# Two-layer graph network on one core: histogram loops written out, and the lowest part of a three-part split moved from VectorE to GpSimd

## The chip, the cores and the metric

One Trainium2 chip, one of its cores. The metric is the device time of one execution in microseconds, as the median of several runs. Times inside an execution come from one profiled execution.

## What is computed

The reference runs two graph layers over 6250 nodes with 64 features and 206250 edges that are sorted by `dst`. Each is preceded by a layer norm and a relu, and its result is added to the nodes. The change touches the first layer alone:

```python
head = entity_emb[edge_index[0]]          # edge_index = (src, dst)
tail = entity_emb[edge_index[1]]
rel = relation_emb[edge_type]
att_scores = jax.nn.sigmoid(jnp.concatenate([head, rel], axis=-1) @ att_w + att_b)
neighbor_emb = att_scores * tail
aggr_emb = jax.ops.segment_sum(neighbor_emb, edge_index[0], num_segments=N_ENTITIES)
return jnp.tanh(aggr_emb @ W_w.T + W_b)
```

The sum runs over `src`, while the edges come sorted by `dst`. The second layer is an attention over the same edges, with a softmax per `src`.

## The kernel before

Edges lie on 128 partitions in 62 chunks (`CHUNKS`) of 128 x 26 edges (`T = 26`), two chunks being a pair (`PAIRS = 31`). The kernel is a row of stages, each a block of its own with a barrier behind it:

- `front` loads the indices and makes a histogram of `src`: how many edges each node has. VectorE makes two one-hot tiles for each chunk (`onehots`, lines 496 and 497: the low seven bits into `lo_hot`, the rest into `hi_hot`), and TensorE multiplies them, 26 matmuls a chunk, into `counts` (line 357). Tiles have two buffers. The pairs are run by hardware loops, `pairs` (line 224), cut into pieces by other work at `STEP_A` to `STEP_D`: means, spans, bases, and at `STEP_C` a set of transposes on TensorE (line 380). VectorE waits on `s_counted` before it overwrites a buffer (line 429).
- `sort` finds for each edge its place in the order of `src` and its gated feature row, and GpSimd scatters the records to memory (line 625).
- `relation_layer` reads the records in the order of `src` and sums the 64 features of each node. SyncE loads a chunk's records (line 965). On VectorE, for each chunk in `split`: `rel` is the edge's node less the block's base (line 1070); `lo` is its one-hot, 128 x 26 columns (line 1074); the feature, in fp32, is cut into three bf16 parts. ScalarE copies the highest to `high` (line 1043), VectorE makes the remainder `rest` in fp32 (line 1076), whose upper half is the middle part, and from it the lowest part `low` (line 1080). TensorE adds all three with 78 matmuls a chunk into `acc` (line 1015); before each pair it loads the column addresses of the blocks into registers (line 1019). All tiles have two buffers, and VectorE waits on `s_used` for TensorE to give one back (line 1069). After the 62 chunks come four (`SECONDS`) of 24 columns with rows that straddle two blocks; GpSimd gathers those with 48 indirect DMAs (line 977), issued from the start of the stage. `either` (line 946) reads a flag and chooses between two branches; in this data the sorted one (`slow` is false) runs, and GpSimd does nothing further in it.
- `relation_nodes`, `attention_layer` and `attention_nodes` follow. Of these the change takes one semaphore out: the index list of the attention's first gather (`k.idx0`) was awaited by GpSimd at line 1404.

Of the kernel before, what the change touches and what calls it, by code (L numbers as in the profile page):

```python
# [173 lines left out]
def front(k):  # L174
# [3 lines left out]
    with ExitStack() as ctx:  # L178
        tile, bank, sem = helpers(k, ctx)
        src_i, dst_i, typ_i, tmp_i = (tile(n, [P, NT], I32) for n in ("src_i", "dst_i", "typ_i", "tmp_i"))  # L180
        iota_i = tile("iota_i", [P, P], I32)
# [22 lines left out]
        turned = [tile(f"turned{a}", [P, COLS, P], BF16) for a in range(3)]  # L204
# [19 lines left out]
        def pairs(eng, body, first, end):  # L224

            with eng.Fori(first, end) as i:
                body(i)

        with nc.Block() as block:
# [122 lines left out]
            def _(pe):  # L352
                def body(i):
                    for b in range(2):
                        pe.wait_ge(s_hot, 4 * i + 2 * b + 2)
# [6 lines left out]
                pairs(pe, body, 0, STEP_A)  # L362
# [4 lines left out]
                pairs(pe, body, STEP_A + 1, STEP_B)  # L367
# [5 lines left out]
                pairs(pe, body, STEP_B + 1, STEP_C)  # L373
# [8 lines left out]
                pairs(pe, body, STEP_C + 1, PAIRS)  # L382
# [8 lines left out]
            def _(dve):  # L391
# [42 lines left out]
                pairs(dve, body, 1, STEP_A)  # L434
# [12 lines left out]
                pairs(dve, body, STEP_A, STEP_B)  # L447
# [7 lines left out]
                pairs(dve, body, STEP_B, STEP_C)  # L455
# [8 lines left out]
                pairs(dve, body, STEP_C, STEP_D)  # L464
# [10 lines left out]
                pairs(dve, body, STEP_D, PAIRS)  # L475
# [444 lines left out]
def relation_layer(k):  # L920


    nc = k.nc
    with ExitStack() as ctx:
        tile, bank, sem = helpers(k, ctx)
        rec = [tile(f"rec_r{b}", [P, T, REC]) for b in range(2)]
# [3 lines left out]
        rel = [tile(f"rel{b}", [P, T], BF16) for b in range(2)]  # L930
        lo = [tile(f"lo_r{b}", [P, P, T], BF16) for b in range(2)]
        high = [tile(f"high{b}", [P, T, D], BF16) for b in range(2)]
        rest = [tile(f"rest_r{b}", [P, T, D]) for b in range(2)]
        low = [tile(f"low{b}", [P, T, D], BF16) for b in range(2)]
        acc = ctx.enter_context(nc.psum_tensor("acc", [P, 7 * 512], F32))
        zeros = tile("zeros_r", [1, 512], BF16)
        s_zero, s_second, s_idx, s_got, s_in, s_high, s_rest, s_split, s_used, s_all, s_dve, s_passed, s_ends = (
            sem(n + "_r") for n in ("s_zero", "s_second", "s_idx", "s_got", "s_in", "s_high", "s_rest", "s_split", "s_used",
                                    "s_all", "s_dve", "s_passed", "s_ends"))
        s_rec = [sem(f"s_rec_r{b}") for b in range(2)]  # L940
# [13 lines left out]
        def second_rows(m):  # L954

            return second[:, m * S2:(m + 1) * S2, :].rearrange("p s (e c) -> p (s e) c", e=SUPER)

        with nc.Block() as block:
            @block.sync
            def _(sp):  # L960
                def body(i):
                    for b in range(2):
                        wait(sp, s_rest, 2 * i + b - 1)
                        for e in range(SUPER):
                            sp.dma_start(rec[b][:].rearrange("p (s e) c -> p s e c", e=SUPER)[:, :, e, DST:REC],
                                         records_v[bass.ds(i * 2 + b, 1), :, :, e, DST:REC].rearrange("n p s c -> (n p) s c")).then_inc(s_rec[b], 16)
# [8 lines left out]
            def _(pool):  # L975
                for h in range(SECOND):
# [27 lines left out]
            def _(pe):  # L1004
# [4 lines left out]
                def add(n, b, tiles, to):  # L1009
                    pe.wait_ge(s_high, n + 1)  # L1010
                    pe.wait_ge(s_split, n + 1)
# [6 lines left out]
                def body(i):  # L1018
# [9 lines left out]
                    for b in range(2):  # L1028
                        add(2 * i + b, b, T, lambda j: bass.ds(block_at(b * TS + j), D))
# [3 lines left out]
                for m in range(SECONDS):  # L1033
                    add(CHUNKS + m, m % 2, tiles2, lambda j: slice((m * S2 + j + 1) * D, (m * S2 + j + 2) * D))
# [4 lines left out]
            def _(act):  # L1039
                def copy(n, b, of, tiles):  # L1040
                    act.wait_ge(s_in, n + 1)
                    wait(act, s_used, n - 1)
                    nc.scalar.copy(high[b][:, 0:tiles, :], of[:, :, H0:REC]).then_inc(s_high, 1)

                def body(i):
                    for b in range(2):
                        copy(2 * i + b, b, rec[b][:], T)

                each(body)
                for m in range(SECONDS):  # L1050
                    copy(CHUNKS + m, m % 2, second_rows(m), tiles2)
                act.wait_ge(s_all, 1)
                for j in range(4):
                    nc.scalar.copy(k.sums[:, j * 8:(j + 1) * 8, :], acc[:, j * 512:(j + 1) * 512].rearrange("p (h d) -> p h d", d=D)).then_inc(s_passed, 1)

            @block.vector
            def _(dve):
                v = nc.vector
                c = Chain(dve, s_dve, 2 * 2)
                v.memset(zeros[:], 0.0).then_inc(s_zero, 1)  # L1060

                def split(n, b, of, base, tiles, slow, arrived):
                    arrived()
                    if slow:
                        wait(dve, s_got, SCATTERED * n if not isinstance(n, int) or n <= CHUNKS else SCATTERED * CHUNKS + 16 * tiles2 * (n - CHUNKS))
                        v.tensor_copy(idx[:, 0:tiles], of[:, :, DST]).then_inc(s_idx, 1)
                        dve.wait_ge(s_got, SCATTERED * (n + 1) if not isinstance(n, int) or n < CHUNKS else SCATTERED * CHUNKS + 16 * tiles2 * (n - CHUNKS + 1))
                        c.then(v.tensor_tensor(of[:, :, H0:REC], got[:, 0:tiles, :], bc(of[:, :, GATE], 2, D), ALU.mult))
                    wait(dve, s_used, n - 1)
                    c.mark(v.tensor_tensor(rel[b][:, 0:tiles].rearrange("p (s e) -> p s e", e=SUPER), of[:, :, SRC].rearrange("p (s e) -> p s e", e=SUPER),  # L1070
                                           bc(base, 2, SUPER), ALU.subtract))
                    c.wait()
                    dve.sem_inc(s_in, 1)
                    c.mark(v.tensor_tensor(lo[b][:, :, 0:tiles], k.iota_b[:, :, 0:tiles], bc(rel[b][:, 0:tiles], 1, P), ALU.is_equal))
                    dve.wait_ge(s_high, n + 1)
                    v.tensor_tensor(rest[b][:, 0:tiles, :], of[:, :, H0:REC], high[b][:, 0:tiles, :], ALU.subtract).then_inc(s_rest, 1)
                    dve.wait_ge(s_rest, n + 1)
                    mid = rest[b][:].rearrange("p t d -> p (t d)").bitcast(BF16).rearrange("p (t d e) -> p t d e", d=D, e=2)
                    c.wait()
                    v.tensor_tensor(low[b][:, 0:tiles, :], rest[b][:, 0:tiles, :], mid[:, 0:tiles, :, 1], ALU.subtract).then_inc(s_split, 1)  # L1080

                def way(slow):
                    c.per_turn = 6 if slow else 4
# [943 lines left out]
```

## Time and profile before

| | us |
|---|---|
| median of 3 runs | 4949.2 |
| lowest and highest | 4949.07, 4949.41 |
| profiled execution | 4949.68 |
| span from its first to its last instruction | 4948.0 |
| VectorE busy | 3843.8 (78%) |
| GpSimd busy | 3258.7 (66%) |
| TensorE matmuls busy | 2697.9 (55%) |
| ScalarE busy | 2601.6 (53%) |

In the profile PE is TensorE, PEld its weight loads, DVE VectorE, ACT ScalarE, POOL GpSimd, SP SyncE. The busy shares are means over stages with different limits, so they have to be read stage by stage. Matmuls are pipelined, so the distance of two starts tells more than the length of one.

### The profile page before, as it was taken

To read this page: it belongs to the slowest core of one execution; us is meant where nothing else is said; L and a number is where in the kernel's file an instruction comes from. 1 tells how busy PE (TensorE), PEld (TensorE's weight loads), DVE (VectorE), ACT (ScalarE), POOL (GpSimd) and SP (SyncE) were. 2 spreads that over 40 slices of the span, in tenths; PEclk is the share of its full clock that TensorE was granted. 3 is DMA by queue.
4 is the path that set the end of the run, shared out by engine and by line. 5 is a ranking of instruction groups with operands and counts; after the bars stand their busy time and mean duration, and the time that the engine had idled before them with its cause. 6 is when DMAs were issued, how large, how long until landed. Compare 5 with 4: busy or idle time off the path is not lost. (4 is left out here: it accounts for less than half of the span.)

```text
span 4948.0 us, 70654 instructions
## 1 busy us (share of the span) xinstructions
PE 2697.9 (55%) x21110; PEld 1687.3 (34%) x21110; DVE 3843.8 (78%) x9123; ACT 2601.6 (53%) x5276; POOL 3258.7 (66%) x3388
## 2 busy tenths in 40 slices
PE   7777766676667666762988433333333333333333
PEld 7644444444444444442888211111111111111113
DVE  8999988898888888883998367666676666766664
ACT  4166666566656665661222455555555555555552
POOL 0057777777777777777300677777777777777774
PEclk9555555555555555555776655555555555555556
DMA  5222222222222222224875544444444444444431
GB/s 59 65 80 88 88 87 81 85 88 87 84 81 88 87 84 81 88 72 98 175 154 103 111 119 118 127 127 128 117 119 128 128 128 119 121 123 127 128 94 36
DMA packets 691470, 507.85 MB, mean 103 GB/s; under 512 B 588445, under 2 KB 605213, under 8 KB 691108
## 3 DMA queue, kind: packets, MB, share of 16 engines
q1 hardware_dynamic: 573012, 246.99, 20.9%
q0 software_dynamic: 108736, 196.93, 13.2%
q10 hardware_dynamic: 9360, 59.56, 3.0%
q8 instruction: 171, 2.80, 0.2%
q14 instruction: 191, 1.56, 0.1%
HBM read 289.96 MB, written 213.26 MB: 102 GB/s over the span
## 5 line engine op out<-in xcount | busy, mean ns | idle before, releaser
L625 POOL DMA_INDIRECT records<-rec,place x1612 | 1550.9, 962 | 747.9 <-issue 465.9
L1409 POOL DMA_INDIRECT got_a<-kv_table,idx_a x1612 | 1525.0, 946 | 496.2 <-issue 489.2
L861 DVE SCALAR_TENSOR_TENSOR same_before<-p_src,src_f,before 128x128 bf16<-128x128 f32 x1612 | 775.0, 536 | 0.0
L1575 DVE TENSOR_TENSOR prod<-got_a,wide 128x1664 f32<-128x1664 f32 x62 | 117.1, 1888 | 586.3 <-DMA got_a<-kv_table,idx_a 586.3
L668 PE MATMUL p_src<-fields,select 3*128 3x512 bf16 x434 | 248.3, 572 | 561.9 <-DVE same_before L861 561.4
L1430 PE MATMUL p_z<-attr_t,w_t 128*128 128x512 f32 x248 | 219.0, 987 | 603.6 <-ACT soft L1474 603.6
L1434 PE MATMUL p_a<-relu,w_t 128*128 128x512 f32 x248 | 228.9, 1027 | 503.4 <-DVE relu L1559 315.6
L643 PE MATMUL p_look<-table_low,lo_hot_t 128*128 128x98 bf16 x1612 | 410.2, 281 | 0.0
L643 PE MATMUL p_look<-table_rest,lo_hot_t 128*128 128x98 bf16 x1612 | 409.7, 280 | 0.0
L643 PE MATMUL p_look<-table,lo_hot_t 128*128 128x98 bf16 x1612 | 402.3, 278 | 0.0
L731 ACT ACTIVATE h_gated<-p_h,gate_s 128x64 f32<-128x64 f32 x1586 | 372.3, 315 | 40.7 <-ACT gate_s L725 1.7
L725 ACT ACTIVATE gate_s<-logit 128x4 f32<-128x4 f32 x434 | 88.0, 203 | 549.3 <-DVE logit L821 549.3
L1015 PE MATMUL acc<-high,lo_r 128*128 128x64 bf16 x1708 | 345.9, 246 | 48.8 <-DVE low L1080 46.0
L712 ACT ACTIVATE lo_away<-p_lo,minus_number 128x512 bf16<-128x512 f32 x434 | 285.5, 658 | 123.2 <-PE p_lo L666 116.8
L653 PE MATMUL p_h<-window,dst_hot 128*128 128x64 bf16 x4836 | 345.5, 243 | 0.0
L1015 PE MATMUL acc<-rest_r,lo_r 128*128 128x64 bf16 x1708 | 344.7, 246 | 0.0
L1015 PE MATMUL acc<-low,lo_r 128*128 128x64 bf16 x1708 | 344.6, 245 | 0.0
L1015 PEld LDWEIGHTS acc<-high,lo_r 128*128 128x128 bf16 x1708 | 291.5, 171 | 57.2 <-issue 57.0
L653 PEld LDWEIGHTS p_h<-window,dst_hot 128*128 128x128 bf16 x4836 | 309.0, 134 | 0.0
L851 DVE TENSOR_SCALAR dst_hot<-p_dst,number 128x512 bf16<-128x512 f32 x434 | 306.6, 707 | 2.3 <-issue 1.8
L715 ACT ACTIVATE lo_hot_t<-lo_away,ones 128x512 bf16<-128x512 bf16 x434 | 299.9, 691 | 14.3
L668 PEld LDWEIGHTS p_src<-fields,select 3*128 3x128 bf16 x434 | 43.0, 99 | 766.9 <-DVE same_before L861 766.9
(372 smaller groups left out, 8183.4 us busy)
## 6 DMA issues: line engine op xcount, KB each, us to landing
sums<-packed_a ACTq DMA_DIRECT2D x62, 936.0 KB, 3.8
q_starts<-zero_q SPq DMA_DIRECT2D x62, 884.0 KB
rec_r<-records SPq DMA_DIRECT2D x124, 442.0 KB, 5.2
qin<-q_starts SPq DMA_DIRECT2D x62, 884.0 KB, 6.8
attr_a<-records SPq DMA_DIRECT2D x62, 442.0 KB, 4.9
records<-rec,place POOLq DMA_INDIRECT x1612
got_a<-kv_table,idx_a POOLq DMA_INDIRECT x1612
stage<-in_edge_attr SPq DMA_DIRECT2D x61, 416.0 KB, 3.8
```

The costliest lines, as they stand in the source:

```text
L625: nc.gpsimd.indirect_dma_start(k.records, bass.IndirectOffsetOnAxis(ap=place[b][:, t:t + 1], axis=0), rec[b][:, t, :], None).then_inc(s_se ...
L643: last = nc.tensor.matmul(p_look[qb][:, j * 2 * HI:(j + 1) * 2 * HI], lo_hot_t[qb][:, j * P:(j + 1) * P], part, start=(e == 0), stop=(e == 2))
L653: last = nc.tensor.matmul(p_h[qb][:, j * D:(j + 1) * D], dst_hot[qb][:, j * P:(j + 1) * P], part, start=(e == 0), stop=(e == 2))
L668: nc.tensor.matmul(p_src[:, 0:m * P], k.select[:, NODE, :], rows, start=True, stop=True).then_inc(s_src, 1)
L712: nc.scalar.activation(lo_away[qb][:, 0:m * P], p_lo[:, 0:m * P], ACT.Abs, bias=k.minus_number[:]).then_inc(s_lo_away, 1)
L715: nc.scalar.activation(lo_hot_t[qb][:, 0:m * P], lo_away[qb][:, 0:m * P], ACT.Relu, bias=k.ones[:, 0:1], scale=-1.0).then_inc(s_lo_hot, 1)
L731: last = nc.scalar.activation(to, p_h[qb][:, j * D:(j + 1) * D], ACT.Copy, scale=gate[b][:, t:t + 1])
L851: v.tensor_scalar(dst_hot[qb][:, 0:m * P], p_dst[:, 0:m * P], k.number[:], None, ALU.is_equal).then_inc(s_dst_hot, 1)
L861: last = v.scalar_tensor_tensor(same_before[:, first:first + j + 1, :].rearrange("p g e -> p (g e)"), p_src[:, 0:(j + 1) * P], k.src_f[:, ...
L1015: last = nc.tensor.matmul(acc[:, to(t // SUPER)], lo[b][:, :, t], part, start=False, stop=True, skip_group_check=True)
L1409: nc.gpsimd.indirect_dma_start(got[b][:, t, :], None, k.kv_table, bass.IndirectOffsetOnAxis(ap=idx[b][:, t:t + 1], axis=0)).then_inc(s_got ...
L1434: nc.tensor.matmul(p_a[:, 0:c1 - c0], k.w2_t[:], relu[:, c0:c1], start=True, stop=True).then_inc(s_net, 1)
```

## The change

In `front` the hardware loops become Python loops, so every instruction stands in the program, and the two one-hot tiles get a third buffer; one `turned` tile moves into the place of `tmp_i`.

In `relation_layer` all chunk tiles get a third buffer (`B = 3`). VectorE's order becomes: `rel` of the next chunk, one-hots of this chunk, lowest part of this chunk (up to chunk 15), remainder of the next chunk. From chunk 16 on (`FIRST_BY_GPSIMD`), straddling chunks included, GpSimd makes the lowest part, once it has issued its 48 gathers, which now stand inside the branches. `s_split` is one semaphore per buffer. The wait for the records' buffer goes by the one-hots (`s_lo`) instead of the remainder (`s_rest`). The record tiles hold only the columns that are loaded.

```diff
+        k.lo_hot.append(tile("lo_hot2", [P, P, T], BF16))
+        k.hi_hot.append(tile("hi_hot2", [P, HI, T], BF16))
...
-        def pairs(eng, body, first, end):
-
-            with eng.Fori(first, end) as i:
+        def pairs(body, first, end):
+
+            for i in range(first, end):
                 body(i)
...
-                    for b in range(2):
-                        wait(dve, s_counted, 2 * i + b - 1)
-                        onehots(k, hot, bass.ds(i * 2 * T + b * T, T), b)
+                    for n in (2 * i, 2 * i + 1):
+                        wait(dve, s_counted, n - 2)
+                        onehots(k, hot, bass.ds(n * T, T), n % 3)
...
+    B, FIRST_BY_GPSIMD = 3, 16
...
+        def lowest(eng, b, tiles):
+
+            mid = rest[b][:].rearrange("p t d -> p (t d)").bitcast(BF16).rearrange("p (t d e) -> p t d e", d=D, e=2)
+            return eng.tensor_tensor(low[b][:, 0:tiles, :], rest[b][:, 0:tiles, :], mid[:, 0:tiles, :, 1], ALU.subtract)
...
-                    for b in range(2):
-                        wait(sp, s_rest, 2 * i + b - 1)
+                    for n in (2 * i, 2 * i + 1):
+                        wait(sp, s_lo, n - B + 1)
...
                 def way(slow):
+                    for h in range(SECOND):
+                        straddling(h)
                     if not slow:
-                        pool.sem_inc(k.s_passed, 1)
+                        for n in range(FIRST_BY_GPSIMD, CHUNKS + SECONDS):
+                            pool.wait_ge(s_lo, n + 1)
+                            lowest(nc.gpsimd, n % B, T if n < CHUNKS else tiles2).then_inc(s_split[n % B], 1)
                         return
...
                     pe.wait_ge(s_high, n + 1)
-                    pe.wait_ge(s_split, n + 1)
+                    pe.wait_ge(s_split[b], n // B + 1)
...
+                def entered(n):
+                    of, base, tiles = place(n)
+                    arrived(n)
+                    wait(dve, s_lo, n - B + 1)
+                    relative(n, of, base, tiles).then_inc(s_in, 1)
...
+                    entered(0)
+                    remainder(0, rec[0][:], T)
+                    for n in range(CHUNKS + SECONDS):
+                        tiles = place(n)[2]
+                        more = n + 1 < CHUNKS + SECONDS
+                        if more:
+                            entered(n + 1)
+                        dve.wait_ge(s_in, n + 1)
+                        wait(dve, s_used, n - B + 1)
+                        one_hots(n, tiles).then_inc(s_lo, 1)
+                        if not by_gpsimd(n):
+                            dve.wait_ge(s_lo, n + 1)
+                            lowest(v, n % B, tiles).then_inc(s_split[n % B], 1)
+                        if more:
+                            wait(dve, s_used, n + 1 - B + 1)
+                            remainder(n + 1, place(n + 1)[0], place(n + 1)[2])
...
-                nc.vector.tensor_copy(k.idx0[:], k.attr0[:, :, DST]).then_inc(k.s_idx0, 1)
+                c.then(nc.vector.tensor_copy(k.idx0[:], k.attr0[:, :, DST]))
...
-                        if n == 0:
-                            pool.wait_ge(k.s_idx0, 1)
```

`relative`, `one_hots` and `remainder` are the three instructions of lines 1070, 1074 and 1076 under names of their own; `remainder` waits for ScalarE's copy (`s_high`). `by_gpsimd(n)` is `n >= FIRST_BY_GPSIMD`. ScalarE's copy into `high` is as before, with its buffer by `n % B`.

## Rows read from the trace of the kernel before

**Rows 1.** Table by windows: stretch, length, busy time of each engine (instructions), clock, DMA.
```profile
0.00:214.40 214.40, 164.98 (x1665) 153.33 (x1665) 193.79 (x188) 55.39 (x259) 2.38 (x13) 0.76 0.43 55
...
2306.50:2716.30 409.80, 358.08 (x5131) 348.24 (x5131) 379.61 (x268) 105.94 (x70) 76.80 (x48) 0.69 0.74 151
```
**Rows 2.** Timeline of VectorE, one chunk of the first layer: start, length, instruction.
```profile
2638.14 0.20 DVE L1070 TENSOR_TENSOR rel<-rec_r,base 128x26 bf16<-128x26 f32 x1
2638.49 1.89 DVE L1074 TENSOR_TENSOR lo_r<-iota_b,rel 128x3328 bf16<-128x3328 bf16 x1
2640.30 1.89 DVE L1076 TENSOR_TENSOR rest_r<-rec_r,high 128x1664 f32<-128x1664 f32 x1
2642.22 1.89 DVE L1080 TENSOR_TENSOR low<-rest_r 128x1664 bf16<-128x1664 f32 x1
2644.10 0.20 DVE L1070 TENSOR_TENSOR rel<-rec_r,base 128x26 bf16<-128x26 f32 x1
```
**Rows 3.** Line 1070: ns min/median/max, first and last start; who ended its waits.
```profile
L1070 DVE TENSOR_TENSOR rel<-rec_r,base x62: 189/198/207, 2313.5 to 2680.4; 128x26 bf16<-128x26 f32 x62
...
  PE acc L1015: 4.6, 17
```
**Rows 4.** Table by windows, line 1015 alone: PE busy, PEld busy, clock, DMA.
```profile
2638.55:2643.85 5.30, 5.24 (x78) 5.25 (x78) 0.65 0.75 142
2643.85:2644.70 0.85, 0.14 (x3) 0.03 (x1) 1.00 1.20 269
```
**Rows 5.** Timeline of TensorE where one chunk's matmuls follow another's directly.
```profile
2692.00 0.25 PE L1015 MATMUL acc<-low,lo_r 128*128 128x64 bf16 x1
2692.24 0.25 PE L1015 MATMUL acc<-high,lo_r 128*128 128x64 bf16 x1
```
**Rows 6.** Timeline of VectorE in the histogram, a pair and its end.
```profile
171.75 0.82 DVE L497 TENSOR_TENSOR hi_hot<-iota_b,hi_b 128x1274 bf16<-128x1274 bf16 x1
172.48 1.88 DVE L496 TENSOR_TENSOR lo_hot<-iota_b,lo_b 128x3328 bf16<-128x3328 bf16 x1
174.28 0.82 DVE L497 TENSOR_TENSOR hi_hot<-iota_b,hi_b 128x1274 bf16<-128x1274 bf16 x1
175.33 1.89 DVE L496 TENSOR_TENSOR lo_hot<-iota_b,lo_b 128x3328 bf16<-128x3328 bf16 x1 [0.24 <-PE counts L357]
```
**Rows 7.** Waits in the histogram: us in total, times, longest.
```profile
DVE lo_hot L496 <- PE counts L357: 10.4, 26, 3.9
```
**Rows 8.** Timeline of VectorE around the longest of these waits.
```profile
103.38 0.82 DVE L497 TENSOR_TENSOR hi_hot<-iota_b,hi_b 128x1274 bf16<-128x1274 bf16 x1
108.08 1.89 DVE L496 TENSOR_TENSOR lo_hot<-iota_b,lo_b 128x3328 bf16<-128x3328 bf16 x1 [3.89 <-PE counts L357]
```
**Rows 9.** Table by windows in the histogram, all engines, columns as in rows 1.
```profile
20.00:30.00 10.00, 9.39 (x98) 8.80 (x98) 9.56 (x8) 9.28 (x78) 0.00 (x0) 1.00 1.32 118
...
170.00:180.00 10.00, 9.41 (x100) 8.82 (x99) 9.76 (x8) 0.00 (x0) 0.00 (x0) 0.50 0.18 26
```
**Rows 10.** Line 965, the loads of records.
```profile
DMA to landing us min/median/max: 3.7/5.2/9.9
```
**Rows 11.** GpSimd's gathers: all by line 977, then two of its timeline.
```profile
L977 POOL DMA_INDIRECT second<-records,idx x48: 942/1619/2257, 2307.3 to 2396.8; - x48
...
2335.01 1.50 POOL L977 DMA_INDIRECT second<-records,idx  x1 [0.30 <-issue]
2336.80 1.62 POOL L977 DMA_INDIRECT second<-records,idx  x1 [0.30 <-issue]
```
**Rows 12.** Timeline of VectorE over the same two gathers.
```profile
2333.80 1.88 DVE L1076 TENSOR_TENSOR rest_r<-rec_r,high 128x1664 f32<-128x1664 f32 x1
2335.72 1.89 DVE L1080 TENSOR_TENSOR low<-rest_r 128x1664 bf16<-128x1664 f32 x1
```
**Rows 13.** Timeline of GpSimd at the start of the run.
```profile
1.12 0.12 POOL L338 IOTA number_i<- 128x1 int32 x1
...
1.70 0.29 POOL L342 TENSOR_SCALAR_AFFINE_SELECT ident<-ident 128x128 f32<-128x128 f32 x1 [0.16 <-POOL less L340]
```

More of the change, by code:

```diff
@@ L923, in relation_layer @@
     nc = k.nc
+    B, FIRST_BY_GPSIMD = 3, 16
     with ExitStack() as ctx:
         tile, bank, sem = helpers(k, ctx)
-        rec = [tile(f"rec_r{b}", [P, T, REC]) for b in range(2)]
+        rec = [tile(f"rec_r{b}", [P, T, REC - DST]) for b in range(B)]
         second = tile("second", [P, SECOND, SUPER * REC])
@@ L929, in relation_layer @@
         got = tile("got_r", [P, T, D])
[L930 to L934, printed above, removed]
+        rel = [tile(f"rel{b}", [P, T], BF16) for b in range(B)]
+        lo = [tile(f"lo_r{b}", [P, P, T], BF16) for b in range(B)]
+        high = [tile(f"high{b}", [P, T, D], BF16) for b in range(B)]
+        rest = [tile(f"rest_r{b}", [P, T, D]) for b in range(B)]
+        low = [tile(f"low{b}", [P, T, D], BF16) for b in range(B)]
         acc = ctx.enter_context(nc.psum_tensor("acc", [P, 7 * 512], F32))
         zeros = tile("zeros_r", [1, 512], BF16)
[L937 to L940, printed above, removed]
+        s_zero, s_second, s_idx, s_got, s_in, s_high, s_lo, s_used, s_all, s_dve, s_ends = (
+            sem(n + "_r") for n in ("s_zero", "s_second", "s_idx", "s_got", "s_in", "s_high", "s_lo", "s_used",
+                                    "s_all", "s_dve", "s_ends"))
+        s_rec, s_split = ([sem(f"{n}{b}") for b in range(B)] for n in ("s_rec_r", "s_split_r"))
         records_v = k.records.rearrange("(n s p e) c -> n p s e c", s=TS, p=P, e=SUPER)
@@ L975, in _, with straddling @@
             def _(pool):
-                for h in range(SECOND):
+                def straddling(h):
                     nc.gpsimd.indirect_dma_start(
@@ L1058, in _ @@
                 v = nc.vector
-                c = Chain(dve, s_dve, 2 * 2)
+                c = Chain(dve, s_dve)
                 v.memset(zeros[:], 0.0).then_inc(s_zero, 1)
-                def split(n, b, of, base, tiles, slow, arrived):
-                    arrived()
-                    if slow:
[L1065 to L1080, printed above, removed]
@@ L1082, in way, with relative @@
-                def way(slow):
-                    c.per_turn = 6 if slow else 4
-                    c.fewer = 0
-                    def body(i):
-                        c.begin(i)
-                        for b in range(2):
-                            n = 2 * i + b
-                            split(n, b, rec[b][:], k.base1[:, bass.ds(n * TS, TS)], T, slow, lambda: dve.wait_ge(s_rec[b], 16 * SUPER * (i + 1)))
-                        c.end()
-                    each(body)
-                    c.turn, c.n = PAIRS, 0
-                    for m in range(SECONDS):
-                        split(CHUNKS + m, m % 2, second_rows(m), k.base2[:, 1 + m * S2:1 + (m + 1) * S2], tiles2, slow,
-                              lambda: dve.wait_ge(s_second, 16 * SECOND))
+                def relative(n, of, base, tiles):
+                    return v.tensor_tensor(rel[n % B][:, 0:tiles].rearrange("p (s e) -> p s e", e=SUPER), of[:, :, SRC - DST].rearrange("p (s e) -> p s e", e=SUPER),
+                                           bc(base, 2, SUPER), ALU.subtract)
@@ new lines, in one_hots, with remainder, arrived @@
+                def one_hots(n, tiles):
+                    return v.tensor_tensor(lo[n % B][:, :, 0:tiles], k.iota_b[:, :, 0:tiles], bc(rel[n % B][:, 0:tiles], 1, P), ALU.is_equal)
+                def remainder(n, of, tiles):
+                    dve.wait_ge(s_high, n + 1)
+                    v.tensor_tensor(rest[n % B][:, 0:tiles, :], of[:, :, H0 - DST:REC - DST], high[n % B][:, 0:tiles, :], ALU.subtract)
+                def arrived(n):
+                    if n < CHUNKS:
+                        dve.wait_ge(s_rec[n % B], 16 * SUPER * (n // B + 1))
+                    else:
+                        dve.wait_ge(s_second, 16 * SECOND)
@@ new lines, in entered, with way @@
+                def entered(n):
+                    of, base, tiles = place(n)
+                    arrived(n)
+                    wait(dve, s_lo, n - B + 1)
+                    relative(n, of, base, tiles).then_inc(s_in, 1)
+                def way(slow):
+                    if slow:
+                        for n in range(CHUNKS + SECONDS):
+                            unsorted(n)
+                        return
+                    entered(0)
+                    remainder(0, rec[0][:], T)
+                    for n in range(CHUNKS + SECONDS):
+                        tiles = place(n)[2]
+                        more = n + 1 < CHUNKS + SECONDS
+                        if more:
+                            entered(n + 1)
+                        dve.wait_ge(s_in, n + 1)
+                        wait(dve, s_used, n - B + 1)
+                        one_hots(n, tiles).then_inc(s_lo, 1)
+                        if not by_gpsimd(n):
+                            dve.wait_ge(s_lo, n + 1)
+                            lowest(v, n % B, tiles).then_inc(s_split[n % B], 1)
+                        if more:
+                            wait(dve, s_used, n + 1 - B + 1)
+                            remainder(n + 1, place(n + 1)[0], place(n + 1)[2])
```

70 lines of the change are left out of this document (43 added, 27 removed).

## The prediction, made before the change was run

> **What bounds the kernel now.** I first cut the run into its stages with the table by windows. Only two of them are touched: the histogram stage, 214.4 us, and the first layer, 409.8 us of the span of 4948.0 [rows 1]. In both the reader should see VectorE busy nine tenths of the time, and in the first layer TensorE nearly as busy (358.1 us against 379.6); GpSimd works 76.8 us there. All else in the 4948 us is issued by the same lines with the same waits, so a gain or loss in these two stages passes to the end undiluted: the stages follow one another behind a barrier.
>
> Then I read the first layer's VectorE in order of time. One chunk is four instructions: rel 0.20, one-hots 1.89, fp32 remainder 1.89, lowest part 1.89 us [rows 2]. Their starts lie 0.35, 1.81, 1.92 and 1.88 us apart: back to back an instruction starts 0.08 before its predecessor has ended, and where it has to wait for that one's result it starts 0.03 to 0.15 behind it. That is 5.96 us here, and 6.015 over 61 chunks, (2680.4 - 2313.5) / 61, since VectorE also waits now and then for TensorE to give back one of two buffers, 4.6 us in 17 times [rows 3]. The four chunks of straddling rows are 24 columns wide for 26, by proportion 4 x 6.015 x 12/13 = 22.2 us. The loop now costs 62 x 6.015 + 22.2 = 395.1 us.
>
> TensorE is close behind: a chunk's 78 matmuls take 5.24 us, and at the end of a pair of chunks 0.85 us pass in which only the last of them drain and the next pair's addresses are loaded [rows 4]. Between the two chunks of a pair, when nothing is awaited, two starts lie 0.24 apart where 5.24 / 78 = 0.067 is usual, so 0.17 is lost [rows 4, 5]. TensorE's own floor is therefore (2 x 5.24 + 0.85 + 0.17) / 2 = 5.75 us a chunk. Taking work from VectorE can gain at most 0.27 us a chunk.
>
> **The change part by part.**
>
> Histogram loops, three buffers. Within a pair VectorE goes from one chunk to the next 1.80 + 0.73 us after it; at the end of a pair the step from hi to lo is 1.05 instead of 0.73 [rows 6], with 0.24 of it put down to TensorE and the rest to loop and sequencer. There are 26 such waits with 10.4 us in all [rows 7], of which the longest is 3.89 [rows 8] and one more 0.8; the other 24 are the pair ends (10.4 - 3.89 - 24 x 0.24 = 0.8). Written out and with a third buffer VectorE needs chunk n-3 back, not n-2: 24 x 0.32 = 7.7 us go, and the 0.9 goes. The long one comes from TensorE's transposes, some 4 us. With one more chunk of lead it shrinks: the step from hi to the next lo is 4.70 there instead of 0.73, so 3.97 are lost, and one chunk of 2.54 less 0.24 of hand-over, 2.3, are won back. Sum 7.7 + 0.9 + 2.3 = 10.9. What is late next is VectorE itself: TensorE's matmuls come at 9.39 / 98 = 0.096 us, 2.49 a chunk, under VectorE's 2.54, and at 9.41 / 100 where the granted clock is 0.50 instead of 1.00 [rows 9], so the clock decides nothing here. Writing the loops out adds instructions to be fetched; the first layer, written out already, issues a weight load with its matmul every 0.067 us [rows 4], faster than the 0.096 needed, so I cost that at nothing. Bounds: 0 if something else holds the loop, 12.6 if every wait goes. I take 10.9.
>
> First layer, chunks 0 to 15. VectorE now does rel(n+1), one-hots(n), lowest(n), remainder(n+1). The wait behind rel is covered by having rel a step ahead; one wait stays, in front of the lowest part. That is 0.12 + 1.92 + 1.81 + 1.81 = 5.66 us, just under TensorE's 5.75, which the third buffer lets run freely. So 16 x 5.75 = 92 us instead of 96. ScalarE's copy starts a step earlier relative to its user and stays hidden under one-hots and lowest. Loads: SyncE's queue waits for one-hots(n-3) instead of remainder(n-2), about 9 us before their use instead of 8; they land in 5.2 us, at worst 9.9 [rows 10]. Cost nothing; if that cover went, a few us once.
>
> The 48 gathers of straddling rows now stand behind GpSimd's read of the flag, and the lowest parts stand behind the gathers on GpSimd's queue. The last gather starts at 2396.8 [rows 11], and chunk 16's one-hots are due near 2313.5 + 16 x 5.75 + 2 = 2407, so they do not meet; being late would cost its few us once. That semaphores and one index wait are dropped is worth under 0.2 us: a barrier stands at the same place.
>
> First layer, chunk 16 on. VectorE drops the lowest part, GpSimd does it when one-hots(n) is done, while VectorE goes on with remainder(n+1). The question is whether two engines can do this at the same time. The gathers answer one half. The shortest, those before VectorE's loop began, take 0.94 us [rows 11]. Under the loop one started at 2335.01 in the middle of the remainder (2333.80 to 2335.68) and ended 0.83 us after that was over; the next began in the lowest part (2335.72 to 2337.61) and ended 0.81 after that [rows 11, 12]. The some 42 of the 48 that lie in the loop go by VectorE's rhythm, three to a chunk, so that the median of all is 1.62 us. So while VectorE subtracts two tensors of SBUF, GpSimd's reading of SBUF stands still, also in the fp32 subtraction, not in the bf16 one-hots alone. No row shows the other direction, because a gather reads only 128 numbers; I take it as exclusion both ways, held for an instruction.
>
> The Trainium skill (SBUF — State Buffer, Who interferes with whom) says that a VectorE instruction with two SBUF inputs contends with a GpSimd instruction that reads SBUF and that the one that comes second is blocked outright. The half that the trace shows agrees; by that page VectorE is held up as well, and the sum below stands.
>
> GpSimd's time for 1664 elements isn't in the trace. Nearest are its select of 128x128 at 0.29 and an iota of one element a row at 0.12 [rows 13]: 0.17 / 127 = 1.34 ns an element, so 0.12 + 1664 x 1.34 ns = 2.4 us with one input, and with two inputs read one after the other 0.12 + 2 x 2.23 = 4.6. Between them I take the middle, 3.5, an estimate. The Trainium skill (GPSIMD Engine Reference, Elementwise — side-by-side cycle accounting) has 4497 ns for 2048 fp32 elements, by proportion 3.65 here, and by that the sum would come to 5011.
>
> A chunk then costs rel 0.12, one-hots 1.81, remainder 1.89 to its end, the lowest part 3.5, and 0.1 for handing over: 7.42 us. Behind GpSimd's instruction are queued rel(n+2) on VectorE, and behind that everything; TensorE waits for both. Loop: 92 + 46 x 7.42 + 4 x 7.42 x 12/13 = 460.7 us against 395.1, that is +65.6. With -10.9 of the histogram: +54.7. The profiled execution took 4949.68 us, 1.7 more than its span, and the median of the runs is 4949.2, so I count from that: **5004 us**. With GpSimd at 2.4 the chunk is 6.32, the loop 406.0, the sum 4949; at 4.6 it is 8.52, 515.4 and 5059.
>
> **The rivals.**
>
> Faster: the subtractions run side by side, because a long GpSimd instruction doesn't keep VectorE out (or only the bf16 one-hots are kept out, 1.81 + 3.6 = 5.4). Then VectorE needs 0.12 + 1.81 + 1.81 = 3.7, GpSimd 3.6, and TensorE's 5.75 is the bound: 62 x 5.75 + 4 x 5.0 = 376.5, -18.6, with -10.9 **4919.7**. For it: no VectorE instruction in the gathers' stretch is longer than elsewhere, 1.89. Against it: the gathers stand still under exactly these instructions. It decides as soon as the time in which GpSimd keeps VectorE out falls under 2.4 us a chunk, for there the loop's loss equals the histogram's gain.
>
> No change: the two take turns in pieces much smaller than an instruction, so that a chunk costs near 6.3 us; **4949**. The same time comes out if the 2.4 us end holds.
>
> That the change doesn't do what it says: the histogram's 10.9 are not there because TensorE or instruction fetch holds the loop; 11 us more in each case, 5015 for the forecast.
>
> **How the numbers follow.** Exclusion in both directions 0.60, side by side 0.31, shared in pieces 0.09. What a measurement of this kernel can tell from no change is 0.2%, 9.9 us. Of the forecast's own range 4949 to 5059 only the lowest tenth of the cost bounds lies within 0.2%, which I count in the 0.09. The likeliest time is 5004. A range for 8 in 10 has to reach from the side-by-side case, with 10 us for TensorE's gap at the pair ends becoming shorter, to the upper bound of GpSimd's price, 6 us more for hand-overs that cost over 0.1: 4910 to 5065. Chances: faster 0.31, same 0.09, slower 0.60.
>
> **What would show it.** Right: from chunk 16 on starts of rel lie over 7 us apart, GpSimd's subtraction starts as a remainder ends, VectorE stands still or has stretched instructions while it runs, and TensorE waits for low about 2 us a chunk. Chunks 0 to 15 come every 5.75. In the histogram VectorE's steps are 2.54 throughout, one wait of under 2 us is left near 108 us, and the stage ends near 203. Wrong: GpSimd's instructions lie across one-hots that keep their 1.89 us, chunks come at 5.75 with TensorE never waiting; or GpSimd's time is outside 2.4 to 4.6.

## The result, and the profile after

| | before | after |
|---|---|---|
| median (5 runs each, same chip) | 4949.07 us | 4976.66 us |
| lowest and highest | 4948.07, 4949.41 | 4975.64, 4977.02 |
| span of the profiled execution | 4948.0 us | 4973.9 us |

The change makes the kernel slower: ratio 1.0056, 95% interval 1.0044 to 1.0068, or 27.6 us. The forecast of 5004 us lies 5004 - 4976.7 = 27 us above the measured time; its sign and its range hold. Two errors of opposite sign hide behind that: the first layer lost less than forecast, and a stage that the change doesn't touch lost 18.6 us.

The spans differ by 25.9 us. The table goes by the stages of the two traces:

| | before | after | difference | forecast |
|---|---|---|---|---|
| histogram, to the sort's first VectorE instruction | 214.6 | 202.8 | -11.8 | -10.9 |
| sort, first to last scatter's start | 2068.3 | 2086.9 | +18.6 | 0 |
| first layer, from its first memset to the next stage's | 409.8 | 429.9 | +20.1 | +65.6 |
| all the rest | | | -1.0 | 0 |

The table by windows of the kernel after, histogram and first layer (stretch, length, then PE, PEld, DVE, ACT, POOL busy, clock, DMA), is the counterpart of [rows 1]:

```profile
0.00:202.84 202.84, 161.38 (x1665) 153.60 (x1666) 191.17 (x188) 55.41 (x260) 2.37 (x13) 0.76 0.46 59
2313.55:2743.47 429.92, 356.18 (x5132) 347.43 (x5132) 410.73 (x219) 105.94 (x70) 296.29 (x99) 0.70 0.71 144
```

VectorE has 49 instructions fewer than before in the first layer (219 for 268), yet is shown busy 31 us longer, 410.73 for 379.61. Its timeline says why. From the kernel after, four instructions in a row with the next rel behind them, and two from later:

```profile
2417.07 1.89 DVE L1090 TENSOR_TENSOR rest_r<-rec_r,high 128x1664 f32<-128x1664 f32 x1
2418.88 2.94 DVE L1082 TENSOR_TENSOR rel<-rec_r,base 128x26 bf16<-128x26 f32 x1
2421.75 1.88 DVE L1086 TENSOR_TENSOR lo_r<-iota_b,rel 128x3328 bf16<-128x3328 bf16 x1
2423.55 1.88 DVE L1090 TENSOR_TENSOR rest_r<-rec_r,high 128x1664 f32<-128x1664 f32 x1
2425.35 2.94 DVE L1082 TENSOR_TENSOR rel<-rec_r,base 128x26 bf16<-128x26 f32 x1
...
2449.78 4.51 DVE L1090 TENSOR_TENSOR rest_r<-rec_r,high 128x1664 f32<-128x1664 f32 x1 [0.28 <-issue]
...
2728.35 4.30 DVE L1086 TENSOR_TENSOR lo_r<-iota_b,rel 128x3072 bf16<-128x3072 bf16 x1
```

And the timeline of GpSimd in the same kernel:

```profile
2417.24 4.54 POOL L970 TENSOR_TENSOR low<-rest_r 128x1664 bf16<-128x1664 f32 x1 [10.54 <-DVE lo_r L1086]
2423.70 4.54 POOL L970 TENSOR_TENSOR low<-rest_r 128x1664 bf16<-128x1664 f32 x1 [1.92 <-DVE lo_r L1086]
...
2449.58 2.96 POOL L970 TENSOR_TENSOR low<-rest_r 128x1664 bf16<-128x1664 f32 x1 [1.92 <-DVE lo_r L1086]
```

The reader should lay the two over each other. GpSimd's instruction starts 0.17 us after the remainder's and is shown at work for 4.54 us, but while the remainder runs (to 2418.96) it stands still, and the remainder keeps its 1.89. Then GpSimd works, to 2421.78, and now rel, 0.20 us of work in [rows 2], takes 2.94 and ends 0.04 later. So GpSimd holds VectorE out for 2421.78 - 2418.96 = 2.82 us. At 2449.58 GpSimd came first: it took 2.96 undisturbed, and the remainder that started behind it took 4.51 instead of 1.89. At the end a bf16 one-hot stands still in the same way, 4.30 instead of 1.75. From chunk 16 on rel starts every 6.475 us (mean over 42 chunks), and before that every 5.64.

The groups of instructions of the kernel after, GpSimd's costliest two and TensorE's wait in the first layer (busy us, mean ns | idle before, and what ended it):

```profile
L629 POOL DMA_INDIRECT records<-rec,place x1612 | 1570.3, 974 | 735.3 <-issue 473.8
L1456 POOL DMA_INDIRECT got_a<-kv_table,idx_a x1612 | 1525.5, 946 | 496.1 <-issue 488.2
...
L1034 PE MATMUL acc<-high,lo_r 128*128 128x64 bf16 x1708 | 345.2, 246 | 70.9 <-POOL low L970 53.4
```

Each scatter of the sort takes longer. Its line in the kernel before, then in the kernel after (ns min/median/max, first and last start):

```profile
L625 POOL DMA_INDIRECT records<-rec,place x1612: 954/958/1180, 232.8 to 2301.1; - x180
```
```profile
L629 POOL DMA_INDIRECT records<-rec,place x1612: 963/967/1299, 221.0 to 2307.9; - x180
```

Nine ns on each of 1612 are 14.5 us; the mean rose by 12 (962 to 974), which is 19. The difference comes from one place in the program: the eighth of each chunk's 26 scatters has a median of 1116 ns where it had 958. GpSimd's timeline around one such place, at 588.68 in the kernel after and at 598.58 in the kernel before:

```profile
587.41 0.97 POOL L629 DMA_INDIRECT records<-rec,place  x1 [0.30 <-issue]
588.68 1.11 POOL L629 DMA_INDIRECT records<-rec,place  x1 [0.31 <-issue]
```
```profile
597.32 0.96 POOL L625 DMA_INDIRECT records<-rec,place  x1 [0.31 <-issue]
598.58 0.96 POOL L625 DMA_INDIRECT records<-rec,place  x1 [0.30 <-issue]
```

Nor is it the sort alone. The attention stage, behind the first layer, has 49 scatters of its own; their line before, then after:

```profile
L1168 POOL DMA_INDIRECT q_starts<-kvq,first_at x49: 954/958/1448, 2731.9 to 2796.5; - x49
```
```profile
L1217 POOL DMA_INDIRECT q_starts<-kvq,first_at x49: 965/969/1435, 2758.6 to 2822.5; - x49
```

The attention's gathers on the same engine, line 1409 before and 1456 after, have a median of 944 in both kernels. In some profiled runs every GpSimd DMA, these gathers too, is 3 to 4 ns longer.

In the histogram the waits on TensorE are the counterpart of [rows 7], and the timeline that of [rows 6]. From the kernel after, waits first:

```profile
DVE lo_hot L500 <- PE counts L361: 1.6, 1, 1.6
```
```profile
170.29 1.88 DVE L500 TENSOR_TENSOR lo_hot<-iota_b,lo_b 128x3328 bf16<-128x3328 bf16 x1
172.09 0.81 DVE L501 TENSOR_TENSOR hi_hot<-iota_b,hi_b 128x1274 bf16<-128x1274 bf16 x1
172.83 1.88 DVE L500 TENSOR_TENSOR lo_hot<-iota_b,lo_b 128x3328 bf16<-128x3328 bf16 x1
174.63 0.81 DVE L501 TENSOR_TENSOR hi_hot<-iota_b,hi_b 128x1274 bf16<-128x1274 bf16 x1
175.36 1.88 DVE L500 TENSOR_TENSOR lo_hot<-iota_b,lo_b 128x3328 bf16<-128x3328 bf16 x1
```

The 26 waits became one, and the steps are 1.80 and 0.73 or 0.74 at the pair ends too.

### The profile page after: what moved, and what is told of

Its sections match the earlier page's. It is cut to its first block and busy times, and to the rows that moved or that the text cites. A ratio compares the mean times of both kernels' runs of the same rounds, so it can differ in the third digit from the quotient of the medians.

```text
span 4973.9 us, 70315 instructions
## 1 busy us (share of the span) xinstructions
PE 2695.1 (54%) x21110; PEld 1689.5 (34%) x21110; DVE 3871.6 (78%) x9073; ACT 2600.1 (52%) x5276; POOL 3497.0 (70%) x3438
## 3 DMA queue, kind: packets, MB, share of 16 engines
q14 instruction: 192, 1.57, 0.1%
## 5 line engine op out<-in xcount | busy, mean ns | idle before, releaser
L629 POOL DMA_INDIRECT records<-rec,place x1612 | 1570.3, 974 | 735.3 <-issue 473.8
L1034 PE MATMUL acc<-high,lo_r 128*128 128x64 bf16 x1708 | 345.2, 246 | 70.9 <-POOL low L970 53.4
```

What stands on the lines that cost most here:

```text
L629: nc.gpsimd.indirect_dma_start(k.records, bass.IndirectOffsetOnAxis(ap=place[b][:, t:t + 1], axis=0), rec[b][:, t, :], None).then_inc(s_se ...
L1034: last = nc.tensor.matmul(acc[:, to(t // SUPER)], lo[b][:, :, t], part, start=False, stop=True, skip_group_check=True)
```

## The experiments

Each time stands against the kernel before on the same chip in the same session. A run's scatters are judged by their distance from the attention's gathers in the same run, by the medians in ns: 958 - 944 = 14 before, 967 - 944 = 23 after.

**Which part does what.** One run keeps the semaphore of the attention's first index list, one has the histogram's edits alone, one the first layer's alone.

```diff
-        k.s_attr0, k.s_starts, k.s_init = (sem(n) for n in ("s_first_attr", "s_starts", "s_init"))
+        k.s_attr0, k.s_idx0, k.s_starts, k.s_init = (sem(n) for n in ("s_first_attr", "s_first_idx", "s_starts", "s_init"))
```

> The change with one thing undone: the semaphore of the attention's first index list (s_idx0) and the wait on it are kept, so every later semaphore has the number it had before. In the changed kernel the sort stage takes 18.6 us more from its first to its last scatter (2086.9 for 2068.3), with an unchanged instruction stream of its own. Theory A, the semaphore's removal shifts something that the scatters depend on: the stage is back at 2068 and the time near 4976.7 - 18.6 = 4958. Theory B, the histogram's edits do it, or theory C, the first layer's do it: 2087 and 4976.7 stay.

> The kernel before with the histogram's edits alone. The histogram's stage ends 11.8 us earlier in the changed kernel. Theory A (semaphore) or C (first layer): the sort stage stays at 2068, the time is near 4949.1 - 11.8 = 4937. Theory B (the written-out loops, the third buffers and the moved tile slow the scatters): the sort stage takes 2087, and the time is near 4937 + 18.6 = 4956, so that the histogram's edits by themselves lose.

> The kernel before with the first layer's edits alone (three buffers, new order, GpSimd's lowest parts). In the changed kernel the layer's loop takes 20.1 us more and what follows it 1.0 less. Theory A or B: the sort stage stays at 2068, the time is near 4949.1 + 19.1 = 4968. Theory C (a longer program behind the sort slows it): sort 2087, the time near 4987.

| | difference to before | ratio, 95% interval | sort | scatter less gather |
|---|---|---|---|---|
| semaphore kept | +27.0 us | 1.0058, 1.0044 to 1.0071 | 2089.9 | 971 - 947 = 24 |
| histogram alone | -12.2 us | 0.9976, 0.9967 to 0.9985 | 2071.6 | 962 - 947 = 15 |
| first layer alone | +41.2 us | 1.0084, 1.0070 to 1.0098 | 2091.2 | 971 - 947 = 24 |

Theory C holds, A and B fall: the sort gets slower because of the first layer's edits, which lie behind it in the program. Which of them does it is taken up below. The parts add up, -12.2 + 41.2 = 29.0 for the 27.0 to 27.6 of both.

**GpSimd taken out.** The bound `FIRST_BY_GPSIMD` is set to 66, the number of chunks with the straddling ones, so VectorE makes every lowest part. The three buffers and the new order stay.

```diff
-    B, FIRST_BY_GPSIMD = 3, 16
+    B, FIRST_BY_GPSIMD = 3, 66
```

> The changed kernel with VectorE making every lowest part (the bound 16 set to 66): three buffers and the new order remain, GpSimd takes no part. Theory of mutual exclusion: GpSimd's part is the whole loss, 6.47 us a chunk fall to the 5.65 of chunks 0 to 15, 46 x 0.82 + 4 x 0.76 = 41 us less, time near 4936, with the sort's 18.6 still in it. Rival, VectorE and TensorE can't keep 5.65 over all 62 chunks because TensorE's floor of 5.75 comes through once the buffers' lead is used up: about 5 us more, near 4941. Rival, the new order and the lead-in cost as much as GpSimd does: near 4965 or above.

The run takes 4913.90 us against 4946.86, ratio 0.9934 (0.9921 to 0.9948): 33.0 us faster than before and 60 faster than the change, where I expected 41. The 41 came: the layer from its first rel to its last matmul takes 378.5 us, and 420.9 in the kernel after. The rest came from the sort, which is back at 2067.5, 19.4 less. So GpSimd's subtraction costs twice, once where it runs and once in the sort. Chunks 16 to 60 come every 5.64 us like chunks 2 to 15, so TensorE holds nothing up here, and rel is never stretched. Its line in this run:

```profile
L1082 DVE TENSOR_TENSOR rel<-rec_r,base x62: 191/195/201, 2300.3 to 2643.3; 128x26 bf16<-128x26 f32 x62
```

This version beats both kernels.

**What shuts VectorE out.** GpSimd fills `low` with zeros, or casts the remainder into it, in place of its subtraction. The first leaves the lowest parts from chunk 16 on out of the sums, the second doesn't take the middle part off. The edit of the fill:

```diff
-    lowest(nc.gpsimd, n % B, T if n < CHUNKS else tiles2).then_inc(s_split[n % B], 1)
+    nc.gpsimd.memset(low[n % B][:, 0:T if n < CHUNKS else tiles2, :], 0.0).then_inc(s_split[n % B], 1)
```

> The changed kernel with GpSimd filling low with zeros in place of its subtraction, at the same places and with the same waits; the lowest parts from chunk 16 on are left out of the sums. It writes the same bytes and reads nothing. Theory 1, only GpSimd's reads of SBUF shut VectorE out: rel keeps its 0.20 us, chunks from 16 on come at the 5.65 of chunks 0 to 15, and the layer takes 46 x 0.82 + 4 x 0.76 = 41 us less than in the changed kernel. Theory 2, any work of GpSimd in SBUF does: the fill (by the change's own profile 0.19 us for 128x128 fp32, so about 1.2 us here) takes the place of 2.82, chunks near 5.65 with rel stretched to about 1.3. For the scatters of the sort, which are 9 us per thousand slower in the changed kernel and not with 66 in place of 16: if the presence of GpSimd's 50 instructions and waits does it, they stay at 967 ns (sort 2087); if it is the subtraction as an operation, they are at 958 (2068) and the whole run near 4914 against 4947 before.

> The changed kernel with GpSimd copying the remainder into low (fp32 to bf16) in place of its subtraction; from chunk 16 on the lowest part is therefore wrong by the middle part that is not taken off. One input instead of two. Theory 1, GpSimd's read of any kind shuts VectorE out for the whole instruction: rel is stretched still, and GpSimd starts its work as VectorE's remainder ends; the hold is that of a copy, between the 1.34 ns an element of the affine select (2.3 us) and the 2.82 of the subtraction: 2.3 gives a chunk of 5.95. Theory 2, VectorE is shut out only by an instruction with two inputs: rel 0.20, chunks at 5.65.

With the fill the run is 36.3 us faster than before, ratio 0.9927 (0.9910 to 0.9943), and the layer takes 375.6 us. Timeline of that run, VectorE and then GpSimd, where the two overlap:

```profile
2400.35 1.89 DVE L1090 TENSOR_TENSOR rest_r<-rec_r,high 128x1664 f32<-128x1664 f32 x1
```
```profile
2400.49 1.49 POOL L1013 MEMSET low<- 128x1664 bf16 x1 [10.52 <-DVE lo_r L1086]
2404.21 1.49 POOL L1013 MEMSET low<- 128x1664 bf16 x1 [2.23 <-DVE lo_r L1086]
```

The first fill lies wholly inside the remainder, and neither is longer than elsewhere (1.49 and 1.89); rel never takes over 203 ns. Theory 1 holds for writes. The chunk is now 5.56 us, under the 5.65 expected, which was VectorE's own sum with the lowest part in it. TensorE sets the 5.56: VectorE's remainder waits for ScalarE's copy, and that copy waits for a buffer from TensorE. The waits of this run between 2420 and 2660 us (in total, times, longest):

```profile
ACT high L1062 <- PE acc L1034: 177.0, 44, 4.6
DVE rest_r L1090 <- ACT high L1062: 77.7, 43, 2.6
```

With the cast the run is 16.3 us faster than before, 0.9967 (0.9955 to 0.9980). GpSimd and VectorE of that run:

```profile
2422.16 3.18 POOL L1013 CAST low<-rest_r 128x1664 bf16<-128x1664 f32 x1 [1.91 <-DVE lo_r L1086]
2427.23 1.58 POOL L1013 CAST low<-rest_r 128x1664 bf16<-128x1664 f32 x1 [1.90 <-DVE lo_r L1086]
```
```profile
2422.01 1.88 DVE L1090 TENSOR_TENSOR rest_r<-rec_r,high 128x1664 f32<-128x1664 f32 x1
2423.82 1.55 DVE L1082 TENSOR_TENSOR rel<-rec_r,base 128x26 bf16<-128x26 f32 x1
...
2427.82 2.73 DVE L1090 TENSOR_TENSOR rest_r<-rec_r,high 128x1664 f32<-128x1664 f32 x1 [0.65 <-ACT high L1062]
```

An instruction with one input shuts VectorE out as well, so theory 2 falls: rel is stretched to 1.55, and a remainder that comes 0.59 behind a cast takes 2.73. The cast by itself is 1.58 us, under my lower end of 2.3, so the chunk is 5.59 rather than 5.95: the hold of 1.45 (2425.34 - 2423.89) no longer decides, since TensorE's 5.56 does.

By the Trainium skill (SBUF — State Buffer, Who interferes with whom) a VectorE instruction with two SBUF inputs contends with a GpSimd instruction that reads SBUF, "not with one that only writes it". The fill at 1.49 beside an undisturbed 1.89, and the cast that made rel 1.55, agree with both halves.

**The price of one subtraction.** GpSimd makes it twice.

```diff
+    lowest(nc.gpsimd, n % B, T if n < CHUNKS else tiles2).then_inc(s_once, 1)
+    pool.wait_ge(s_once, n - FIRST_BY_GPSIMD + 1)
     lowest(nc.gpsimd, n % B, T if n < CHUNKS else tiles2).then_inc(s_split[n % B], 1)
```

> The changed kernel with GpSimd's subtraction made twice, the same result written again, from chunk 16 on. Exclusion for the whole of every instruction: what VectorE and GpSimd need adds up, 0.11 + 1.81 + 1.81 for VectorE and 2 x 2.82 for GpSimd, 9.4 us a chunk and some tenths for the semaphore between the two, so 46 x 2.9 + 4 x 2.7 = 144 us more than the changed kernel, ratio to before near 1.034. Rival, the second subtraction mostly runs beside VectorE's one-hots (they share rather than exclude, and the 4.5 us that the profile shows for one subtraction are its own time): 4.5 more for GpSimd alone, or 8.0 us and less a chunk where they run side by side.

The run is 163.5 us slower than before, ratio 1.0329 (1.0312 to 1.0347), which is 136 more than the change. A chunk takes 9.23 us, so the second subtraction costs 9.229 - 6.475 = 2.75 us in full. VectorE of that run shows both holds, one inside the remainder's shown time, one inside rel's:

```profile
2423.78 4.64 DVE L1093 TENSOR_TENSOR rest_r<-rec_r,high 128x1664 f32<-128x1664 f32 x1
2428.35 2.94 DVE L1085 TENSOR_TENSOR rel<-rec_r,base 128x26 bf16<-128x26 f32 x1
```

The first hold is 4.64 - 1.88 = 2.76. Exclusion holds; the rival, that the two work side by side, falls.

**What slows the sort.** First GpSimd's share is cut to the four straddling chunks; then it keeps its 50 waits alone, and VectorE makes all lowest parts.

```diff
-    B, FIRST_BY_GPSIMD = 3, 16
+    B, FIRST_BY_GPSIMD = 3, CHUNKS
```
```diff
-    B, FIRST_BY_GPSIMD = 3, 16
+    B, FIRST_BY_GPSIMD = 3, CHUNKS + SECONDS
...
-    lowest(nc.gpsimd, n % B, T if n < CHUNKS else tiles2).then_inc(s_split[n % B], 1)
+    pool.sem_inc(k.s_passed, 1)
```

> The changed kernel with GpSimd making only the lowest parts of the four straddling chunks (bound 16 set to 62). First layer: 62 chunks at about 5.64 as with 66, then four at 6.47 x 12/13 = 6.0 instead of 5.2, so 3 us over the run with 66. Scatters of the sort: if the presence of one subtraction on GpSimd slows them, all 1612 are at 967 ns, the sort takes 2087 and the run 18.6 + 3 = 22 us more than with 66 (about 4936 where before is 4947); if the number of instructions does (50 and their waits against 4), they are at 958 and the run is near 4917.

> The changed kernel with VectorE making all lowest parts, as with 66, while GpSimd still makes its 50 waits from chunk 16 on and increments a semaphore that nothing here reads instead of subtracting. First layer as with 66. Scatters of the sort: if the length of GpSimd's program behind the sort slows them, they are at about 967 ns and the run takes up to 18.6 us more than with 66 (4932 where before is 4947); if the subtraction as an operation does, they are at 958 and the run is near 4914.

Then, both with the bound at 66, one subtraction stands in the branch that isn't taken, and one of a single column is GpSimd's last instruction.

```diff
                     for m in range(SECONDS):
                         gather(CHUNKS + m, tiles2)
+                    lowest(nc.gpsimd, 0, T)
```
```diff
                 for r, (a, b) in enumerate(rounds):
                     pool.wait_ge(s_sums[r], 16 * (b - a))
+                nc.gpsimd.tensor_tensor(column[:], k.ident[:, 0:1], k.ident[:, 1:2], ALU.subtract)
```

> The kernel with VectorE making all lowest parts (66 in place of 16), with one subtraction for GpSimd put behind its gathers in the branch that this data never takes. Nothing more is executed than with 66, where the scatters took 958 ns, the sort 2067.5 us and the run 0.9934 of the time before. Theory P, it is enough that a subtraction stands in GpSimd's program: scatters at 967 ns, sort near 2087, ratio near 0.997. Theory E, a subtraction has to be executed (in an execution before this one, since in this one it comes after the sort): scatters 958, sort 2068, ratio 0.993.

> The kernel with VectorE making all lowest parts (66), and one subtraction of a single column, 128x1, on GpSimd as its very last instruction, behind the last gather of the run. So far the scatters took 967 ns in every kernel in which GpSimd carries out a subtraction or a cast (46, 50 or 4 of them), and 958 to 962 in every one in which it doesn't, among them one with a subtraction in a branch not taken. If what an execution leaves behind on GpSimd slows the scatters of the next, and a subtraction of any size does it: scatters at 967 ns and over, sort near 2087, ratio to before near 0.997, though within the run nothing but the end differs. If it takes a large subtraction, or one at that place in the first layer: scatters 958 to 962, sort near 2068, ratio 0.993.

| GpSimd's added work | ratio, 95% interval | sort | scatter less gather |
|---|---|---|---|
| 4 subtractions | 0.9979, 0.9970 to 0.9989 | 2087.2 | 967 - 944 = 23 |
| 50 casts | 0.9967, 0.9955 to 0.9980 | 2087.0 | 967 - 944 = 23 |
| 50 subtractions, each twice | 1.0329, 1.0312 to 1.0347 | 2087.4 | 967 - 944 = 23 |
| 50 fills | 0.9927, 0.9910 to 0.9943 | 2070.3 | 962 - 947 = 15 |
| 50 waits | 0.9932, 0.9916 to 0.9949 | 2070.7 | 962 - 947 = 15 |
| a subtraction never executed | 0.9930, 0.9913 to 0.9946 | 2067.5 | 958 - 944 = 14 |
| one column at the very end | 0.9932, 0.9919 to 0.9946 | 2068.1 | 958 - 944 = 14 |

The scatters of the run with 4 subtractions, and of the run with one column:

```profile
L629 POOL DMA_INDIRECT records<-rec,place x1612: 963/967/1300, 220.9 to 2308.1; - x180
```
```profile
L629 POOL DMA_INDIRECT records<-rec,place x1612: 954/958/1322, 221.0 to 2289.1; - x180
```

It is all or nothing: four subtractions slow the scatters as fully as a hundred do, though they come behind the sort's last scatter. It is neither the length of GpSimd's program (50 fills or 50 waits do nothing) nor the mere presence of a subtraction in it (theory P falls with the branch not taken). Theory E, that one must be executed, fits every run but has lost its simple form, for the single column is executed and does nothing. Whether the size decides or the place in the first layer, and how an instruction can slow what ran before it in the same execution, stays open: no run here parts these, and that an earlier execution leaves something behind is argued, not shown. The traces add two things that an explanation has to meet. The 49 scatters behind the first layer go the same way in every run, 25 ns over the gathers (26 with the cast) where the sort's are slow and 14 or 15 where they aren't; and the eighth scatter of a chunk has a median of 1112 to 1117 ns in the slow kernels and 958 or 962 in the others.

**What the histogram's gain is made of.** Loops written out as in the change, with two buffers for the one-hots.

```diff
-                        wait(dve, s_counted, n - 2)
-                        onehots(k, hot, bass.ds(n * T, T), n % 3)
+                        wait(dve, s_counted, n - 1)
+                        onehots(k, hot, bass.ds(n * T, T), n % 2)
```

> The histogram's edits alone, as in the run that gained 12.2 us with them, with the written-out loops but two buffers for the one-hots in place of three. By the prediction's split the 24 pair ends cost 0.32 us each for the loop, 7.7 in all, and go with the loops; the third buffer is worth 0.9 + 2.3 = 3.2: the histogram's stage ends 7.7 + 0.6 earlier than before, near 206, the long wait stays at 3.9, ratio near 0.9984. Rival, the 0.24 us put down to TensorE at a pair end are a wait for a buffer, that stays with two: only 24 x 0.08 = 2 us go, the stage ends near 212.5, ratio 0.9996.

The run takes 3.5 us less than before, ratio 0.9993 (0.9984 to 1.0003), which can't be told from no change; the trace tells more. The first scatter starts at 228.95, for 232.81 before and 221.03 after: 3.9 us are the loops', 7.9 the third buffer's. VectorE at a pair end in this run:

```profile
168.51 0.82 DVE L501 TENSOR_TENSOR hi_hot<-iota_b,hi_b 128x1274 bf16<-128x1274 bf16 x1
169.24 1.89 DVE L500 TENSOR_TENSOR lo_hot<-iota_b,lo_b 128x3328 bf16<-128x3328 bf16 x1
171.04 0.82 DVE L501 TENSOR_TENSOR hi_hot<-iota_b,hi_b 128x1274 bf16<-128x1274 bf16 x1
171.99 1.89 DVE L500 TENSOR_TENSOR lo_hot<-iota_b,lo_b 128x3328 bf16<-128x3328 bf16 x1
```

The step at a pair end is 0.95 us, between the 1.05 of [rows 6] and 0.73: the loop was worth 0.10 and the wait for a buffer 0.22. The long wait is 3.12 us, where 3.9 was expected. The rival of this run is nearer. Its expectation misquotes the prediction, which had put 0.24 of the 0.32 down to TensorE; that reading of the row was right.

## Why the prediction was right in sign and off in size

**Histogram.** Right: -11.8 for -10.9. The long wait at [rows 8] shrank from 3.89 to 1.57 us, forecast under 2, and the steps are 2.54 throughout.

**First layer, chunks 0 to 15.** The term was 5.75 us a chunk, and 5.64 was measured. TensorE's floor was too high: the two chunks of a pair run as one, with no 0.17 between them. The table by windows of the kernel after, line 1034 alone, a pair and its end, is the counterpart of [rows 4]:

```profile
2397.69:2408.05 10.36, 10.36 (x155) 10.36 (x156) 0.84 1.00 210
2408.05:2409.00 0.95, 0.23 (x5) 0.13 (x3) 0.74 1.21 302
```

Those two make 11.31 a pair, 5.65 a chunk, no longer above VectorE's 5.66; where VectorE leaves TensorE free, as with the fills, it is 5.56.

**Gathers.** Right: the last starts at 2405.1, and GpSimd is 10.5 us idle before its first lowest part at 2417.24.

**First layer, chunk 16 on.** The mechanism was right in both directions: GpSimd waits under the remainder, VectorE under GpSimd. One term of the sum was mis-sized, "the lowest part 3.5, and 0.1 for handing over". VectorE alone takes 0.11 + 1.81 + 1.81 = 3.73 a chunk, and 6.475 was measured for 7.42 forecast, so GpSimd costs 2.75 with nothing for handing over, the same as the second subtraction in the doubled run; read off the timeline the hold is 2.82. Over 46 chunks the 0.945 makes 43.5 of the 45.5 us by which the layer was missed. The price was taken at the middle of 2.4 and 4.6, and the measured one lies near the lower end. The Trainium skill (GPSIMD Engine Reference, Elementwise — side-by-side cycle accounting) gives 4497 ns for 2048 fp32 elements, by proportion an estimate of 3.65 us here. The trace has 2.96 undisturbed, for a form with one bf16 input and a bf16 output, and the measurement decides. TensorE's waits, forecast near 2 us a chunk, are the 53.4 us in 47 times put down to `low`, 1.1 a chunk.

The break-even that the prediction gave, a hold under 2.4 us, was for histogram and first layer together. Within the layer, moving the work pays only if the hold is under what VectorE saves, 5.64 - 3.73 = 1.9 us a chunk; the cast's 1.45 is, the subtraction's 2.8 is not.

**Not foreseen.** The step that failed is "All else in the 4948 us is issued by the same lines with the same waits, so a gain or loss in these two stages passes to the end undiluted". The sort's lines and waits are the same, and it lost 18.6 us, because its scatters became longer. Without that the change would have cost 27.6 - 18.6 = 9 us, or 0.18%, inside what the prediction called no change. So the right sign was luck: it comes from a loss that no case of mine contained. The rivals fell: the run was nowhere near 4919.7, and the 4949 of turns in small pieces is contradicted by holds of whole instructions.

## What to carry to other kernels

Before a VectorE step goes to GpSimd, set the time for which GpSimd will hold VectorE out against the time VectorE saves, not GpSimd's free time: here 2.8 us were paid for 1.9. Try the change's parts apart: the buffers, the order and the written-out loops were worth 33 us here, and the move to GpSimd cost 60. And compare the untouched stages of every engine that got new kinds of work, with a group of instructions that stayed the same as a yardstick, here the gathers.

## What the runs showed that was not expected

Six kernels execute subtractions or casts of a chunk's size on GpSimd in the first layer. In all six the 1612 scatters of the sort, which comes before it, are 9 ns longer at the median against the gathers, and the sort some 19 us longer; the 49 scatters behind the first layer are 11 ns longer. In the eight others they are not, among them the one whose subtraction is never executed and the one with a single column. The attention's 1612 gathers never changed with it. Why is open.

GpSimd's shown duration contains its standing still: of the 4.54 us in the profile 2.82 lie behind the remainder, and where GpSimd came first it took 2.96. For 1664 columns the three instructions took 1.49 (fill), 1.58 (cast) and 2.96 us (subtraction).
